# The expert bias product on 33 partitions in place of 128

### What is the reference?

```python
h = gelu(einsum('end,edh->enh', xe, W1) + b1[:, None, :])   # 8 experts, 256 -> 1024
y = einsum('enh,ehd->end', h, W2) + b2[:, None, :]          # 1024 -> 256; b2 is [8, 256]
...
out = (weights[:, :, None] * sel).sum(axis=1)               # the two best experts of a node
```

### What was edited?

The memset, the copy and both operands of the bias matmul are cut to partitions 0 to 32. The omitted rows of `b2_rows` held zeros. Nothing else is touched.

```diff
-            pool.memset(b2_raw, 0.0).then_inc(S("b2_zero"), 1)
+            pool.memset(b2_raw[0:33, :], 0.0).then_inc(S("b2_zero"), 1)
@@
-            a.activation(b2_rows, b2_raw, ACT.Copy, scale=WS).then_inc(S("b2_hi"), 1)
+            a.activation(b2_rows[0:33, :], b2_raw[0:33, :], ACT.Copy, scale=WS).then_inc(S("b2_hi"), 1)
@@
-                pe.matmul(ps[:, 6 + u, 0:D], onesq, b2_rows[:, bass.ds(e * D, D)], start=False, stop=True).then_inc(S("e_yp"), 1)
+                pe.matmul(ps[:, 6 + u, 0:D], onesq[0:33, :], b2_rows[0:33, bass.ds(e * D, D)], start=False, stop=True).then_inc(S("e_yp"), 1)
```

### What does the profiler show before the change?

One profiled execution on the slowest core, in us unless ns is written; L12 is line 12 of the kernel. 1 busy time (PEld: TensorE's weight loads), 2 busy tenths in 40 slices (PEclk: granted clock), 3 DMA queues, 4 the chain that ended last, 5 costly groups with the idle time before them and its releaser, 6 DMA issues.

```text
span 954.7 us, 19336 instructions
## 1 busy us (share of the span) xinstructions
PE 823.2 (86%) x6557; PEld 543.0 (57%) x6558; DVE 536.8 (56%) x976; ACT 391.6 (41%) x873; POOL 201.9 (21%) x174
## 2 busy tenths in 40 slices
PE   0689867898889999999999999582599999999992
PEld 0445544454334444444444445482499999999992
DVE  8879985556092234111451136778676666666660
ACT  0567756534002112111131024291266666666661
POOL 5300000000001000000001011100255555555541
PEclk9999979999899999999999999755599999999997
DMA  9000000000000000000001243780022322223224
GB/s 295 19 1 1 2 0 1 1 1 1 1 1 0 0 1 1 0 0 0 1 0 45 88 132 110 269 288 1 23 40 45 49 49 44 44 44 49 50 33 126
DMA packets 32445, 44.28 MB, mean 46 GB/s; under 512 B 3587, under 2 KB 28467, under 8 KB 32339
## 3 DMA queue, kind: packets, MB, share of 16 engines
q1 hardware_dynamic: 22796, 31.42, 9.7%
q0 software_dynamic: 8768, 12.20, 7.7%
q10 hardware_dynamic: 840, 0.13, 0.1%
HBM read 32.59 MB, written 13.70 MB: 48 GB/s over the span
## 4 chain that ended last, share of the span: by engine, by line
PE 81%; DVE 9%; ACT 5%; issue 2%; POOL 1%; SPq 1%; DMA 0%; POOLq 0%; DVEq 0%; ACTq 0%
PE ps L1418 27%; PE ps L1225 15%; PE ps L1226 14%; PE ps L1227 14%; PE ps L1270 3%; ACT mem L1059 2%; PE ps L1468 2%; PE ps L1296 1%; PE ps L1491 1%; PE ps L1297 1%; PE ps L1462 1%; DVE mem L575 1%; PE ps L1286 1%; ACT mem L1161 1%; SPq L377 1%
## 5 line engine op out<-in xcount | busy, mean ns | idle before, releaser
L1225 PE MATMUL ps<-mem 128*128 128x128 f16 (+3 forms) x1376 | 330.8, 266 | 9.4 <-DVE mem L772 3.9
L1226 PE MATMUL ps<-mem 128*128 128x128 f16 (+3 forms) x1376 | 332.8, 266 | 0.0
L1227 PE MATMUL ps<-mem 128*128 128x128 f16 (+3 forms) x1376 | 332.1, 266 | 0.0
L1418 PE MATMUL ps<-mem 128*128 (+2 forms) x1200 | 257.4, 376 | 1.9 <-issue 1.9
L1418 PEld LDWEIGHTS ps<-mem 128*128 128x128 f16 x1200 | 117.8, 98 | 139.2 <-issue 5.2
L1225 PEld LDWEIGHTS ps<-mem 128*128 128x128 f16 (+1 forms) x1376 | 135.4, 98 | 48.3 <-issue 9.4
L1227 PEld LDWEIGHTS ps<-mem 128*128 128x128 f16 (+1 forms) x1376 | 135.8, 99 | 33.0 <-issue 2.1
L1226 PEld LDWEIGHTS ps<-mem 128*128 128x128 f16 (+1 forms) x1376 | 135.4, 98 | 32.4 <-issue 1.6
L470 POOL TENSOR_TENSOR mem<-mem 128x512 f32<-128x512 f32 (+1 forms) x30 | 37.8, 1279 | 513.4 <-ACT mem L1136 286.2
L787 DVE TENSOR_TENSOR mem<-ps,mem 128x512 f32 (+2 forms) x30 | 19.0, 674 | 189.5 <-PE ps L1418 188.8
L1189 ACT ACTIVATE mem<-ps,mem 128x128 f32<-128x128 f32 x352 | 100.8, 369 | 57.7 <-PE ps L1227 57.7
(11 more groups left out here) (268 smaller groups left out, 818.5 us busy)
## 6 DMA issues: line engine op xcount, KB each, us to landing
mem<-L_ffn_W SPq DMA_DIRECT2D x16, 1024.0 KB, 7.6
ysum<-mem SPq DMA_DIRECT2D x5, 512.0 KB, 9.0
xrows<-mem SPq DMA_DIRECT2D x5, 512.0 KB, 7.1
out<-ysum SPq DMA_DIRECT2D x4, 625.0 KB, 6.7
mem<-x SPq DMA_DIRECT2D x2, 768.0 KB, 4.9
mem<-L_gnn_W SPq DMA_DIRECT2D x3, 512.0 KB, 9.5
mem<-L_gnn_Wf SPq DMA_DIRECT2D x4, 256.0 KB, 9.6
mem<-x SPq DMA_DIRECT2D x1, 896.0 KB, 7.1
```

What stands on the lines that cost most here:

```text
L1225: pe.matmul(out_, w_hi, x_hi, start=first, stop=False)
L1226: pe.matmul(out_, w_hi, x_lo, start=False, stop=False)
L1227: return pe.matmul(out_, w_lo, x_hi, start=False, stop=last)
L1418: ins = pe.matmul(ps[:, bass.ds(2 * (c % 2) + f, 1), 0:n], g_[:, s_, f * P:(f + 1) * P], at[:, bass.ds(c * NT + s_, 1), 0:n], start=s_ == ...
```

### How fast was the old version?

| | before |
|---|---|
| median of 3 runs | 959.46 us (956.77 to 962.73) |
| the profiled execution, its own time | 956.77 us |
| span of that execution | 954.7 us |
| TensorE busy | 823.2 us (86%) |
| VectorE busy | 536.8 us (56%) |
| ScalarE busy | 391.6 us (41%) |
| chain that ended last: TensorE | 81% |

### What did the forecast say?

TensorE was taken to bound the expert loop. 0.20 us for each of 44 blocks gives 8.8 us; with perhaps 1 us for transposes, less blocks off the limit, 9.0 us on 959.5 gives 968.5 us, range 962.5 to 973.5.

### What happened to the run time?

The edit cost 0.99% of the run time.

| | before | after |
|---|---|---|
| median, same chip, 7 runs each | 956.77 us (955.17 to 962.73) | 965.89 us (964.76 to 968.36) |
| ratio | | 1.0099, 95% interval 1.0079 to 1.0118 |
| the profiled execution, its own time | 956.77 us | 965.54 us |
| span of that execution | 954.7 us | 963.6 us |
| first to last bias matmul (44 of them) | 696.5 to 938.1: 241.6 us | 694.9 to 946.6: 251.7 us |

The kernel became slower: its median by 9.1 us, and by the ratio 0.99%. A ratio in this document is estimated together with its interval from the fast runs, which are all the runs of the two kernels; it need not equal the quotient of the two medians, which is 1.0095 here. In the profiled executions the loop grew by 10.1 us, the stretch ahead of it came out 1.6 us shorter and the tail behind it 0.4 us longer, which makes the 8.9 us between the spans.

A forecast was written before the change was run, and what follows sets the result against it.

The forecast's parts named there:

- TensorE is the limit in the loop: Expert loop: TensorE is busy for all 40.00 us from 760 to 800 us, so its delays go straight into the end.
- nothing would be gained: Bias product, memset and copy: 256 streamed columns, 128 weight columns and elements per partition stay, so no time back.
- the price from a 34-row product of an earlier stage: Bias product in each block: spacings go from 0.11 to 0.21 us, 0.20 us per block, 8.8 us over 44 blocks.
- the gap arises where the row count changes: TensorE: weight load not overlapped with the neighbouring product where row count changes, 0.10 us going in and 0.10 coming out.
- perhaps 1 us for the transpose behind the bias product: Float32 transpose following the bias product: its load may be somewhat longer, perhaps 1 us more in all.
- blocks off the limit: Some of the loop's first and last blocks are not TensorE-limited, so the sum is left at 9.0 us.
- The strongest way to the other side: Gap belongs to the 34-row product's place (operands, destination bank) or the queue hides it; kernel stays at 959.5 us.
- the 1% at which the prediction divided its chances: Whole kernel: chance 0.03 of faster by over 1%, 0.53 of within 1%, 0.44 of slower by over 1%.

### Why was the prediction right?

The cause, outright: on TensorE products of 33 and of 64 rows fall into one class and products of 65, 96 and 128 rows into another (read from the equal prices of 33 and 64; fewer than 33 were not tried), and at a change from one class to the other the weight load does not run ahead of its matmul. The 33-row bias product stands between 128-row products, so each of the 44 blocks pays for one change in and one out: its weight load and that of its follower start together with their matmuls, where they started 0.11 us ahead before, and both matmuls start after 0.21 us in place of 0.11. With the bias product on 64 rows the loop took 251.7 us and on 65 rows 241.6 us, against 251.7 us in the changed kernel and 241.6 us in the kernel before. The Trainium skill ("TensorEngine Tiling (Array Packing)", section "Key Properties") says that changing the tiling mode drains TensorE, and its section "Available Configurations" lists a division into two tiles of 64 rows each. If the 33-row product is run in that division, the step between 64 and 65 rows and the two late weight loads agree with the rule. With the 33-row product issued twice in a row, the second started 0.12 us after the first, so it is the change and not the narrow product that costs. The division itself, and what the engine does in the added 0.1 us, are not seen in a trace.

- The prediction said that TensorE is the limit in the loop, so that each delay of it reaches the end. Right: it is busy for all of a 40 us stretch in both kernels, at a granted clock of 1.00, and of the 10.1 us that the loop grew none came back behind it: the tail became 0.4 us longer.
- It said that nothing would be gained, since a product's time goes by its 256 columns and the memset and copy by their elements per partition. Right: the memset took 1797 ns after 1806, the copy 1910 after 1911, and the weight load 93 after 98. A 33-row product that follows another starts after 0.12 us, about as 128-row products do (0.11). With memset and copy put back and the matmul alone at 33 rows, the loop took the same 251.7 us.
- It took the price from a 34-row product of an earlier stage, 0.10 us on either side, 0.20 us per block. Right for these two sides: the mean spacings went from 0.109 to 0.207 us and from 0.111 to 0.211 us.
- It said that the gap arises where the row count changes. That was too wide: with 96 rows among products of 128 the kernel took 958.64 us beside 959.46 us before, ratio 0.9987 (0.9965 to 1.0008). With 65, 96 and 128 rows the loop had one length, 241.6 us.
- It allowed perhaps 1 us for the transpose behind the bias product, and took about as much off again for blocks off the limit, at 9.0 us in all. Both terms were mis-sized: the transposes hand over 0.042 us later (0.273 after 0.231 us), 1.8 us for 44 blocks, and all 44 bias products paid for their change in, so next to nothing was to be taken off. The loop grew by 10.1 us. That the medians stand 9.1 us apart, close to the sum of 9.0, is partly luck: the stretch ahead of the loop, which the change does not slow, was 1.6 us shorter in the one execution of each kernel that was profiled.
- The strongest way to the other side was that the gap belongs to the place of the 34-row product or is hidden in the loop. It did not happen: the bias product kept its place and its operands, and with 33 rows in place of 128 both of its spacings grew by 0.10 us. Moved to the start of the output products, between other neighbours, it still started 0.09 us later than the product there before, and its follower 0.10 us later. The place sets the size, though: by the spacings 0.178 us per block there, 0.240 us beside the transposes. That kernel took 963.93 us beside 959.46 us, ratio 1.0054 (1.0032 to 1.0076), and its loop grew by 7.2 us.
- The forecast of 968.5 us was 2.6 us above the measured 965.89 us, because it was added to a median of 959.46 us, while the kernel before ran at 956.77 us beside the changed one. As a ratio it was 1.0094 against a measured 1.0099 (1.0079 to 1.0118). The interval reaches to both sides of the 1% at which the prediction divided its chances, 0.53 below and 0.44 above, so the runs do not say on which side the change falls.

### What carries over to other kernels?

Cutting the contraction rows of a matmul gives no time back, since time goes by columns: in these traces products of 128, 256 and 512 columns follow each other after 0.06, 0.11 and 0.22 us, and a 33-row product of 256 columns follows another after 0.12 us. Look instead at what stands beside it. A lone product on 33 to 64 rows in a stream of full ones costs about 0.2 us here; pad it with rows of zeros to 65 or more, or put such products side by side so that they share one change in and out (two in a row were run here). A price like this is read from the starts of neighbouring matmuls and from when the weight load begins, not from busy time; a small-row product elsewhere in the same trace can give it before anything is changed.

The kernel before has 20 products of 34 rows and 20 of 33 rows in its earlier stages, with the same late starts: one of the 33-row products stands among products of 512 columns and starts after 0.31 us, its follower after 0.32 us, where the full ones there follow each other after 0.22. Whether padding them would gain was not tried.

### What was not expected of the hardware?

- The price is a sharp step: loops of 251.7 us at 64 rows and 241.6 us at 65.
- Two narrow products side by side keep the beat of 0.12 us, although the second loads its own weights: its load starts 0.01 us after the first product does.
- A float32 transpose pair right behind the narrow product also hands over later itself, 0.273 us after 0.231. With the narrow product moved away from it, it was 0.218 us (the 0.231 holds a few longer ones, up to 0.33; most are 0.22). Why was not isolated; the trace shows only that behind the narrow product its first weight load starts together with its first matmul, and 0.11 us ahead of it otherwise.
